# A transformer layer on eight cores: one trimmed score chunk, a safety bound taken one unit sooner, state increments summed in pairs, and a tail cut into halves

## The chip, the cores and the metric

The kernel runs on the eight cores of one Trainium2 chip, as one program on all of them. Each core works alone on its own rows; no data passes between cores. The metric is the device time in microseconds (us) of the slowest of the eight cores, as the median of several runs.

Each core has a matrix engine (TensorE, PE in the profile; its weight loads are PEld), a vector engine (VectorE, DVE), an activation engine (ScalarE, ACT), a general engine (GpSimd, POOL) and an engine that here only issues transfers (SyncE, SP). Matrix results land in PSUM, which has eight banks of 128 x 512 fp32.

## The reference

One layer with two sublayers on `x` of shape (2, 2048, 256), fp32. The attention sublayer has 16 heads of 16 channels and adds two results: a causal softmax attention `y`, and a second causal product `y2` over the residuals of the first.

```python
x = x + _layernorm(attn(_layernorm(x)))
x = x + _layernorm(ffn(_layernorm(x)))
# attn: v is the input itself, split in heads
attn_p = softmax(where(causal, (q @ k.T) * scale, -1e9)); y = attn_p @ v
e  = v[1:] - y[:-1]                       # residuals
qa = -leaky_relu(-q[1:] * scale, 0.02);  ka = sigmoid(0.02 * (x[:-1] @ W_k2) * scale)
y2 = tril(qa @ ka.T) @ e                  # one row later
return merge(y) @ W_proj + merge(y2) @ W_proj
# ffn: 256 -> 768 -> 256, integer weights / 127
h = silu(x @ Wg.T) * (x @ Wu.T);  return h @ Wd.T
```

## The kernel before

Each core holds one batch and one block of 512 query rows of the output, and all keys in front of it. The sequence is worked in five **stretches**: three of 512 rows (the blocks in front of the own block, whose residuals `e` the second product needs) and the own block as two halves of 256 rows. In each stretch the 16 heads are worked in four **groups** of four heads, so there are 20 groups, q = 0 to 19; the own halves are groups 12 to 15 and 16 to 19. A group runs over its key chunks of 128 in **units**: 3, 7 and 11 units a group in the first three stretches, 7 and 8 in the own halves, 144 in all (unit 0 to 143; group 4 begins at unit 12). In the own halves a unit holds two key chunks side by side (`PACK` is 2), 256 query columns each.

One unit on PE: `scores` of half 0 (two of the four heads) into two banks of `s_ps`, `values` of the unit two before (sums into `o_ps`), `scores` of half 1 into the two other banks, and then the **steps** that a table hangs on this unit. On ACT: two `exp` (L607), one for each half, from `s_ps` into `probs`. PE may write a half of `s_ps` again when ACT has read it, and ACT may read when PE has written, so with little buffering the two engines follow each other half by half. POOL zeroes what is above the diagonal (`affine_select`, L547).

The table (`schedule()`) gives each step a unit; every engine walks it in the same order. The steps that matter here:

- `S (n, s)`: projection of block n, part s (L1155), six matmuls of 512 columns. The last of block 1 is `S (1, 3)`, on unit 9. ACT and DVE split it in two fp16 parts, DVE takes the largest value (L726), and from the four largest values of a block a **bound** on the scores follows: DVE product (L769), `B (1)` on PE (L1250, unit 10), DVE `flag` (L781). PE loads the flag near the end of the last unit of the stretch, 11, and branches on it: with a large bound it would take another path, which these inputs do not take.
- `T (q)`: transposes of a group's attention sums; DVE then divides (`normalised`) and POOL subtracts from `v_next` (L556), which gives `e_padded`.
- `G (q)`, groups 0 to 11: the **increment** of the state that the second product carries on: four fp32 matmuls over the chunks, 64 stationary columns (`ka_tokens`) by 64 moving columns (`e_padded`), into half of a bank of `aux_ps` (L1264); DVE adds it to `state` (`added`). `G (0)` stands on unit 8, `G (1)` on 11, `G (2)` on 14, `G (3)` on 17, and the others on unit 6 of the group after.
- In the own halves `A`, `M`, `y`, `Y` make the second product from `state` and the chunks (L1278, L1264, L1175, L1178, L1284).

SP issues the transfers in a written order, among them the stores of the split projections to `parts_dram` and their way back as `k_stack` and `q_stack` (L422, L424). Group 4 begins when the four transfers of block 1 for its first two groups have landed.

**The tail** begins when the last `values` are done. Groups end with a projection (L1145) into `tail_ps`. PE then keeps itself busy with 38 matmuls that nobody reads (L1367) while DVE works through two layer norms with 256 rows as two tiles of 128: `normed` of the sums into `attended` (L887), `x1 = x_own + attended` on both tiles at once (L911), moments and a Newton chain of small operations, `normed` into `x1n` (L887). PE transposes `x1n` into one bank of `aux_ps` (step `N`, four transposes, L1293), ACT casts the bank to fp16 (`x1n_t_hi`, L671), DVE subtracts for the low part (`x1n_t_lo`, L925), and then PE makes the six hidden sums of the feed-forward (step `u`, L1185; eight matmuls each, gate before up). After the down projection (L1306) comes a third layer norm, the last add on DVE (L963) and one store of 256 KB (L516).

## Time and profile before

| | us |
|---|---|
| median of 3 runs | 384.21 (384.17 to 385.65) |
| the profiled execution, its own time | 384.6 |
| its span, slowest core (core 0) | 382.9 |
| spans of the eight cores | 379.5 to 382.9 |
| PE busy | 354.5 (93%) |
| ACT busy | 298.9 (78%) |
| DVE / POOL busy | 160.2 / 88.7 |
| share of the chain that ended last: PE / ACT / DVE | 78% / 9% / 6% |

The profiled execution is 0.4 us above the median of the runs, and its time is 1.7 us above its span. "Chain that ended last" is the work followed back from the last instruction, at each step to what released it. A busy share is an average over stretches with different limits, so the stretches are read one by one. "PEclk" is the clock that TensorE was granted, as a share of its upper level; 1.00 is 2.4 GHz and 0.50 is 1.2 GHz.

### The profile page before, as it was taken

To read this page: it belongs to the slowest core of one execution; us is meant where nothing else is said; L and a number is where in the kernel's file an instruction comes from. 1 tells how busy PE (TensorE), PEld (TensorE's weight loads), DVE (VectorE), ACT (ScalarE), POOL (GpSimd) and SP (SyncE) were. 2 spreads that over 40 slices of the span, in tenths; PEclk is the share of its full clock that TensorE was granted. 3 is DMA by queue.
4 is the path that set the end of the run, shared out by engine and by line. 5 is a ranking of instruction groups with operands and counts; after the bars stand their busy time and mean duration, and the time that the engine had idled before them with its cause. 6 is when DMAs were issued, how large, how long until landed. Compare 5 with 4: busy or idle time off the path is not lost.

```text
span 382.9 us, 9027 instructions; the slowest of 8 cores (379.5 to 382.9 us)
## 1 busy us (share of the span) xinstructions
PE 354.5 (93%) x3544; PEld 150.9 (39%) x3544; DVE 160.2 (42%) x456; ACT 298.9 (78%) x346; POOL 88.7 (23%) x186
## 2 busy tenths in 40 slices
PE   6879989999999999999999999999999999997982
PEld 2434334433323322233222345445454555544461
DVE  4686546453525225462070122222125644442735
ACT  2479767888899998889999998989988897793040
POOL 7305450512222040020302232210200132202010
PEclk9999998999999999999999999999999999999988
DMA  7856787215321201352042625021000000000000
GB/s 178 133 174 163 205 205 162 73 44 130 98 50 41 84 0 43 84 137 58 0 161 53 168 56 175 15 43 50 2 9 3 9 3 9 2 29 2 1 0 32
DMA packets 35398, 27.56 MB, mean 72 GB/s; under 512 B 11129, under 2 KB 34426, under 8 KB 35346
## 3 DMA queue, kind: packets, MB, share of 16 engines
q1 hardware_dynamic: 35354, 26.96, 27.9%
q8 instruction: 30, 0.49, 0.5%
q14 instruction: 14, 0.11, 0.1%
HBM read 16.46 MB, written 10.49 MB: 70 GB/s over the span
## 4 chain that ended last, share of the span: by engine, by line
PE 78%; ACT 9%; issue 6%; DVE 6%; POOL 0%; DVEq 0%; ACTq 0%; POOLq 0%
PE o_ps L1115 30%; PE s_ps L1098 20%; ACT probs L607 7%; PE aux_ps L1155 6%; PE s_ps L1313 3%; PE aux_ps L1264 3%; PE aux_ps L1255 2%; PE aux_ps L1167 2%; PE aux_ps L1185 2%; PE aux_ps L1306 1%; PE s_ps L1185 1%; PE aux_ps L1175 1%; PE aux_ps L1178 1%; PE aux_ps L1284 1%; PE aux_ps L1241 1%
## 5 line engine op out<-in xcount | busy, mean ns | idle before, releaser
L607 ACT ACTIVATE probs<-s_ps 128x1024 f32<-128x1024 f32 (+1 forms) x288 | 272.4, 990 | 36.6 <-PE s_ps L1098 32.0
L1115 PE MATMUL o_ps<-probs,v_and_one 128*32 128x256 f32 (+3 forms) x1728 | 147.7, 444 | 0.4 <-POOL probs L547 0.4
L1098 PE MATMUL s_ps<-q_stack,k_stack 52*128 52x256 f16 (+3 forms) x864 | 109.6, 306 | 10.4 <-ACT probs L607 6.8
L1098 PEld LDWEIGHTS s_ps<-q_stack,k_stack 52*128 52x128 f16 x864 | 31.8, 93 | 122.3 <-ACT probs L607 63.5
L547 POOL TENSOR_SCALAR_AFFINE_SELECT probs<-probs 128x256 f32<-128x256 f32 x128 | 50.1, 409 | 120.4 <-ACT probs L607 120.3
L1115 PEld LDWEIGHTS o_ps<-probs,v_and_one 128*32 128x32 f32 x1728 | 41.5, 109 | 43.4 <-issue 28.1
L556 POOL TENSOR_TENSOR e_padded<-v_next,y_padded 128x256 f32<-128x256 f32 (+1 forms) x20 | 12.7, 633 | 122.7 <-DVE y_padded L848 119.5
L1155 PE MATMUL aux_ps<-xn_t_parts,w_parts 128*128 128x512 f16 x96 | 24.6, 381 | 1.3 <-DVE xn_t_parts L975 1.0
L833 DVE COPY o_t<-o_ps 128x512 f32<-128x512 f32 (+1 forms) x20 | 11.6, 582 | 23.6 <-PE o_ps L1115 23.4
L741 DVE TENSOR_SCALAR parts_sb<-aux_ps 128x512 f16<-128x512 f32 x10 | 6.9, 692 | 32.6 <-PE aux_ps L1155 23.8
L840 DVE TENSOR_SCALAR inv_sum<-aux_ps 128x16 f32<-128x16 f32 (+1 forms) x20 | 3.4, 171 | 34.7 <-PE aux_ps L1255 34.7
L753 DVE SCALAR_TENSOR_TENSOR parts_sb<-aux_ps,parts_sb 128x512 f16<-128x512 f32 x18 | 12.4, 689 | 9.6 <-ACT parts_sb L635 9.3
L1013 DVE SCALAR_TENSOR_TENSOR local_products<-aux_ps,qa_unscale,before 128x512 f32<-128x512 f32 x16 | 12.0, 748 | 10.3 <-PE aux_ps L1278 10.1
L1313 PE MATMUL s_ps<-probs 128*128 128x512 bf16 x38 | 11.0, 458 | 3.1 <-DVE probs L1039 3.1
L671 ACT CAST x1n_t_hi<-aux_ps 128x512 f16<-128x512 f32 x2 | 1.2, 586 | 15.7 <-PE aux_ps L1293 15.7
L1264 PE MATMUL aux_ps<-e_padded,ka_tokens 128*64 128x64 f32 x128 | 12.0, 234 | 1.3 <-issue 1.3
L1167 PE MATMUL aux_ps<-w_parts,xn_t_parts 128*128 128x256 f16 x96 | 12.9, 274 | 0.2 <-DVE w_parts L982 0.2
L1155 PEld LDWEIGHTS aux_ps<-xn_t_parts,w_parts 128*128 128x128 f16 x96 | 7.5, 97 | 12.4 <-issue 3.8
L1255 PE MATMUL aux_ps<-ident_f,o_t 128*128 128x128 f32 x64 | 11.2, 287 | 0.6 <-DVE o_t L833 0.6
L1264 PEld LDWEIGHTS aux_ps<-e_padded,ka_tokens 128*64 128x64 f32 x128 | 9.3, 141 | 5.5 <-issue 5.5
L567 POOL TENSOR_TENSOR half_hidden_lo<-w_int,ka_tokens 128x256 f16<-128x256 f32 x9 | 6.0, 670 | 21.5 <-ACT ka_tokens L614 21.0
L1167 PEld LDWEIGHTS aux_ps<-w_parts,xn_t_parts 128*128 128x128 f16 x96 | 8.3, 98 | 4.6 <-issue 3.8
(158 smaller groups left out, 307.2 us busy)
## 6 DMA issues: line engine op xcount, KB each, us to landing
parts_dram<-parts_sb SPq DMA_DIRECT2D x20, 256.0 KB, 2.6
k_stack<-parts_dram SPq DMA_DIRECT2D x14, 192.0 KB, 3.8
q_stack<-parts_dram SPq DMA_DIRECT2D x14, 192.0 KB, 4.3
parts_dram<-parts_sb SPq DMA_DIRECT2D x20, 128.0 KB, 3.4
x_block<-in_x SPq DMA_DIRECT2D x4, 512.0 KB, 6.3
xn_dram<-xn_block SPq DMA_DIRECT2D x4, 512.0 KB, 4.3
v_next<-xn_dram SPq DMA_DIRECT2D x12, 128.0 KB, 3.1
ka_stack<-parts_dram SPq DMA_DIRECT2D x4, 192.0 KB, 4.1
```

The source lines that it names most:

```text
L547: nc.gpsimd.affine_select(tile, tile, [[0, 2], [1, P]], ALU.is_ge, fill=no_weight, base=0, channel_multiplier=-1).then_inc(masked, 1)
L556: nc.gpsimd.tensor_tensor(e[:, q % 2, 0:k, :, place(q)], vnext[:, q % 2, 0:k].rearrange("p i (j d) -> p i j d", d=D), y[:, q % 2, 0:k, :, ...
L607: nc.scalar.activation(pr[:, unit % PRING, half, :, t0:t1], s_ps[:, 2 * half:2 * half + 2, t0:t1], ACT.Exp, scale=exp_scale).then_inc(prob ...
L753: last = nc.vector.scalar_tensor_tensor(hi_lo[:, s, 1], src, scale, hi_lo[:, s, 0], ALU.mult, ALU.subtract).then_inc(lo_ready, 1)
L1013: nc.vector.scalar_tensor_tensor(am[:, q % 2, c], bank.rearrange("p (j t) -> p j t", j=HG), usc[:], before[:].unsqueeze(1).to_broadcast([P ...
L1098: last = nc.tensor.matmul(s_ps[:, 2 * half + odd, at + t0:at + LEN[q]], ks[of, pair, chunk * P:(chunk + 1) * P], qs[of, pair, OFF[q] + t0: ...
L1115: last = nc.tensor.matmul(o_ps[PAD * j:PAD * (j + 1), q % 2, t0:LEN[q]], va[:, chunk, v0:v0 + PAD], pr[:, unit % PRING, j // 2, j % 2, at ...
L1155: last = nc.tensor.matmul(bank, wparts[:, of_w, k, c0:c0 + P], xparts[:, k, of_x], start=(k == 0 and i == 0), stop=(k == KT - 1 and i == 2 ...
L1167: last = nc.tensor.matmul(out, xparts[:, k, of_x, tok], wparts[:, of_w, k, 0:C], start=(k == 0 and j == 0), stop=(k == KT - 1 and j == 2), ...
L1255: last = nc.tensor.transpose(bank[:, i * P:(i + 1) * P], ot[:, i * P:(i + 1) * P], idf[:])
L1264: last = nc.tensor.matmul(bank[half_of(q), r * CG:(r + 1) * CG], kan[:, n % 2, c0 + c, q % NG * CG:(q % NG + 1) * CG], e[:, q % 2, c, :, p ...
L1313: nc.tensor.matmul(s_ps[:, 1 + i % 3], pr[:, 0, 0, 0, 0:P].bitcast(BF16)[:, 0:P], pr[:, 0].rearrange("p a b t -> p (a b t)").bitcast(BF16) ...
```

## The change

**Trimmed last chunk.** In the last unit of each own group the second key chunk lies on the diagonal, so only the second 128 of its 256 queries see it. `chunks_of` now puts it 128 columns further left, `scores` computes only those 128 columns, and `exp` covers 384 columns a head instead of 512. The masks and `values` already worked on the visible columns only.

**Sooner bound.** `S (1, 3)` moves from unit 9 to unit 8.

**Paired increments.** `G` stays only for odd q and makes both increments of a pair: four matmuls of 128 stationary by 128 moving columns. Of the 128 x 128 result, two 64 x 64 blocks are used. `e_padded` gets 16 columns more, so that one access pattern reaches the even group's columns and the odd group's. DVE makes two operations after it instead of one after each. POOL's wait before it writes over a slot of `e_padded` is for the pair's `G`.

**Tail.** GpSimd adds tile 0 of `x1` and, at the end, tile 0 of the output, and DVE adds tile 1. The transposes `N` go into two banks, one for each half of the channels, tile 0 first; ACT and DVE make the high and low parts half by half, and the first hidden sum starts on the first half. `hidden_sums` takes channel halves as its outer loop everywhere. The last store is made in two of 128 rows. The matmuls that nobody reads are 36 instead of 38.

```diff
+EPART = TPB * HG * PAD + D
-WARM, KEEP_WARM = (26, 12), 38
+WARM, KEEP_WARM = (26, 12), 36
-    add(0, [(3, "X", (1, 0)), (3, "X", (1, 1)), (4, "S", (1, 0)), (5, "S", (1, 1)), (7, "S", (1, 2)), (9, "S", (1, 3)), (10, "B", (1,))])
+    add(0, [(3, "X", (1, 0)), (3, "X", (1, 1)), (4, "S", (1, 0)), (5, "S", (1, 1)), (7, "S", (1, 2)), (8, "S", (1, 3)), (10, "B", (1,))])
-            add(q + 1, [(3, "T", (q,)), (6, "G", (q,))])
+            add(q + 1, [(3, "T", (q,))] + [(6, "G", (q,))] * (q % 2))
...
             if PACK[q] > 1:
-                return [(k * LEN[q], PACK[q] * u + k) for k in range(PACK[q])]
+                return [(k * (P if u == UNITS[q] - 1 else LEN[q]), PACK[q] * u + k) for k in range(PACK[q])]
...
-                    t0, t1 = 0, PACK[q] * LEN[q]
-                    if PACK[q] == 1:
-                        t0 = min(at + first_query(q, chunk) for at, chunk in chunks_of(q, u))
+                    t0 = min(at + first_query(q, chunk) for at, chunk in chunks_of(q, u))
+                    t1 = max(at + LEN[q] for at, chunk in chunks_of(q, u))
...
-                for half in range(2):
-                    sp.wait_ge(out_ready, half + 1)
-                    sp.dma_start(rows(t["out"], half * HALF, HALF), x1n[:]).then_inc(out_stored, 16)
+                sp.wait_ge(out_ready, 1)
+                sp.dma_start(rows(t["out"], 0, HALF), x1n[:]).then_inc(out_stored, 16)
+                sp.wait_ge(out_first, 1)
+                sp.dma_start(rows(t["out"], HALF, P), x1n[:, 0:1]).then_inc(out_first_stored, 16)
+                sp.wait_ge(out_ready, 2)
+                sp.dma_start(rows(t["out"], HALF + P, P), x1n[:, 1:2]).then_inc(out_stored, 16)
...
+                        elif (name, args) == ("E", (NS - 1, 2)):
+                            pool.wait_ge(a_normed, CPH + 1)
+                            pool.wait_ge(own_in, 16)
+                            nc.gpsimd.tensor_tensor(x1[:, 0], x_own[:, CPH], a[:, 0], ALU.add).then_inc(x1_first, 1)
+                        elif (name, args) == ("Z", (NS - 1, 2)):
+                            pool.wait_ge(f_normed, CPH + 1)
+                            nc.gpsimd.tensor_tensor(x1n[:, 0], a[:, 0], x1[:, 0], ALU.add).then_inc(out_first, 1)
...
+                            if n == NS - 1:
+                                act.wait_ge(n_first_up, 1)
+                                nc.scalar.copy(xh[:, 0], last_x1[0]).then_inc(x1_hi, 1)
+                                step_up(act, name, *args)
+                                nc.scalar.copy(xh[:, 1], last_x1[1]).then_inc(x1_hi, 1)
...
+                    for p in (q - 1, q):
+                        sums = bank[half_of(p), p % 2 * CG:(p % 2 + 1) * CG]
+                        mine = run[half_of(p), p % NG]
+                        last = nc.vector.tensor_copy(mine, sums) if q < NG else nc.vector.tensor_tensor(mine, mine, sums, ALU.add)
...
+                        for k, sem in enumerate((xl_first, done)):
+                            dve.wait_ge(x1_hi, k + 2)
+                            nc.vector.tensor_tensor(xl[:, k], last_x1[k], xh[:, k], ALU.subtract).then_inc(sem, 1)
...
-                        t0 = first_query(q, chunk) if PACK[q] == 1 else 0
+                        t0 = first_query(q, chunk)
...
+                        if name == "G":
+                            for c in range(TPB):
+                                both = epair[:, :, c * HG * PAD:(c + 1) * HG * PAD].rearrange("p o (j d) -> p o j d", d=PAD)[:, :, :, 0:D]
+                                last = nc.tensor.matmul(bank[:, 0:2 * CG], kan[:, n % 2, c, (q % NG - 1) * CG:(q % NG + 1) * CG], both,
+                                                        start=(c == 0), stop=(c == TPB - 1), skip_group_check=True)
...
+                            for i in range(CPH):
+                                pe.wait_ge(x1n_ready, CPH + i + 1)
+                                for k in range(KT):
+                                    last = nc.tensor.transpose(last_x1[k][:, i * P:(i + 1) * P], x1n[:, i, k * P:(k + 1) * P], idf[:])
+                                    if i == CPH - 1 and k == 0:
+                                        last.then_inc(n_first_up, 1)
```

What stands on PE at the end of the first stretch, units 8 to 11 and the begin of unit 12. L1264 is `G`, L1155 `S`, L1255 `T`, L1250 `B`, L1098 `scores`, L1115 `values`; the numbers are places in PE's program. Before:

```order
48 L1098 MATMUL s_ps<-q_stack,k_stack 128x256 x2
49 L1098 MATMUL s_ps<-q_stack,k_stack 128x128 x2
50 L1264 MATMUL aux_ps<-e_padded,ka_tokens 64x64 x4
51 L1098 MATMUL s_ps<-q_stack,k_stack 128x512 x2
52 L1115 MATMUL o_ps<-probs,v_and_one 32x384 x4
53 L1098 MATMUL s_ps<-q_stack,k_stack 128x512 x2
54 L1155 MATMUL aux_ps<-xn_t_parts,w_parts 128x512 x6
55 L1255 MATMUL aux_ps<-ident_f,o_t 128x128 x4
56 L1098 MATMUL s_ps<-q_stack,k_stack 128x384 x2
```

Now, at the same place (lines of the changed kernel: L1191 is `S`, L1134 `scores`, L1151 `values`, L1297 `T`, L1307 the paired `G`, L1386 the load of the flag):

```order
49 L1134 MATMUL s_ps<-q_stack,k_stack 128x128 x2
50 L1191 MATMUL aux_ps<-xn_t_parts,w_parts 128x512 x6
51 L1134 MATMUL s_ps<-q_stack,k_stack 128x512 x2
52 L1151 MATMUL o_ps<-probs,v_and_one 32x384 x4
53 L1134 MATMUL s_ps<-q_stack,k_stack 128x512 x2
54 L1297 MATMUL aux_ps<-ident_f,o_t 128x128 x4
...
64 L1386 ISA x2
65 L1134 MATMUL s_ps<-q_stack,k_stack 128x256 x2
66 L1134 MATMUL s_ps<-q_stack,k_stack 128x128 x2
67 L1307 MATMUL aux_ps<-e_padded,ka_tokens 128x128 x4
68 L1438 COMPARE_AND_BRANCH
69 L1134 MATMUL s_ps<-q_stack,k_stack 128x512 x2
```

`S (1, 3)` stands where `G (0)` stood, and the paired `G (1)` behind the flag has four matmuls of 128 x 128.

What stands on PE in the tail, from the matmuls that nobody reads on. Before:

```order
669 L1367 MATMUL s_ps<-w_gate_sb 128x512 x38
670 L1293 MATMUL aux_ps<-ident_f,x1n 128x128 x4
671 L1185 MATMUL s_ps<-x1n_t_hi,w_gate_sb 128x256
672 L1185 MATMUL s_ps<-x1n_t_lo,w_gate_sb 128x256
673 L1185 MATMUL s_ps<-x1n_t_hi,w_gate_sb 128x256
674 L1185 MATMUL s_ps<-x1n_t_lo,w_gate_sb 128x256
675 L1185 MATMUL s_ps<-x1n_t_hi,w_up_sb 128x256
```

Now (L1423, L1342 and L1226 are the same three):

```order
676 L1423 MATMUL s_ps<-w_gate_sb 128x512 x36
677 L1342 MATMUL aux_ps<-ident_f,x1n 128x128
678 L1342 MATMUL o_ps<-ident_f,x1n 128x128
679 L1342 MATMUL aux_ps<-ident_f,x1n 128x128
680 L1342 MATMUL o_ps<-ident_f,x1n 128x128
681 L1226 MATMUL s_ps<-x1n_t_hi,w_gate_sb 128x256
682 L1226 MATMUL s_ps<-x1n_t_lo,w_gate_sb 128x256
683 L1226 MATMUL s_ps<-x1n_t_hi,w_up_sb 128x256
684 L1226 MATMUL s_ps<-x1n_t_lo,w_up_sb 128x256
```

The transposes alternate between two banks, and the first four matmuls of the first hidden sum need only the first channel half.

## Rows read from the trace of the kernel before

**Rows 1.** Spans and mean granted clock of cores 0 and 7

```profile
core 0: 382.9 us, clock 0.988
core 7: 382.0 us, clock 0.987
```

**Rows 2.** Core 0, one own half: busy time of each engine, granted clock, DMA share

```profile
212.00:286.00 74.00, 70.59 (x1016) 34.28 (x1016) 18.17 (x51) 67.36 (x71) 12.92 (x24) 1.00 0.24 66
```

**Rows 3.** Timeline, first stretch's end: start, us, engine, line, what [idle before <-releaser]

```profile
47.15 0.65 PE L1264 MATMUL aux_ps<-e_padded,ka_tokens 128*64 128x64 f32 x8 [0.75 <-issue]
...
49.15 1.47 PE L1155 MATMUL aux_ps<-xn_t_parts,w_parts 128*128 128x512 f16 x6
...
53.41 0.24 PE L1250 MATMUL aux_ps<-head_of_channel,peak_prod 128*1 128x8 f32 x4 [1.02 <-DVE peak_prod L769]
...
55.62 0.34 PE L1098 MATMUL s_ps<-q_stack,k_stack 52*128 52x256 f16 x4 [0.71 <-DVE flag L781]
...
55.90 1.04 PE L1264 MATMUL aux_ps<-e_padded,ka_tokens 128*64 128x64 f32 x8
...
56.87 0.61 PE L1098 MATMUL s_ps<-q_stack,k_stack 52*128 52x512 f16 x2
```

**Rows 4.** The last transfer that group 4 waits for: its issue and its landing

```profile
L424 SPq DMA_DIRECT2D q_stack<-parts_dram x1: 443/443/443, 49.8 to 49.8; - x1
...
DMA to landing us min/median/max: 5.2/5.2/5.2
```

**Rows 5.** Core 0, two stretches at the lower clock (columns as in rows 2)

```profile
56.00:59.40 3.40, 3.40 (x21) 1.17 (x22) 2.37 (x10) 1.84 (x2) 1.11 (x3) 0.50 0.31 84
366.60:370.10 3.50, 3.50 (x19) 2.51 (x18) 0.85 (x2) 1.06 (x3) 0.67 (x1) 0.51 0.00 0
```

**Rows 6.** Groups of instructions, shapes apart: exp of 512 and of 384 columns a head

```profile
L607 ACT ACTIVATE probs<-s_ps 128x1024 f32<-128x1024 f32 x240 | 235.2, 1025 | 29.4 <-PE s_ps L1098 25.7
...
L607 ACT ACTIVATE probs<-s_ps 128x768 f32<-128x768 f32 x48 | 38.1, 814 | 7.1 <-PE s_ps L1098 6.3
```

**Rows 7.** The chain that ended last, own half: start, us, what

```profile
223.50 0.61 PE aux_ps L1264 x8
...
238.75 0.64 PE aux_ps L1284 x4
...
240.71 0.34 PE s_ps L1098 x4
```

**Rows 8.** Timeline of the tail, from the unread matmuls to the first hidden sum

```profile
354.98 8.37 PE L1367 MATMUL s_ps<-w_gate_sb 128*128 128x512 f16 x38
...
359.07 0.69 DVE L911 TENSOR_TENSOR x<-x_own,attended 128x512 f32<-128x512 f32 x1
...
362.72 0.73 DVE L887 TENSOR_SCALAR x1n<-x,mv 128x256 f32<-128x256 f32 x2
...
363.60 0.63 PE L1293 MATMUL aux_ps<-ident_f,x1n 128*128 128x128 f32 x4 [0.26 <-DVE x1n L887]
364.27 0.59 ACT L671 CAST x1n_t_hi<-aux_ps 128x512 f16<-128x512 f32 x1 [15.69 <-PE aux_ps L1293]
364.98 0.69 DVE L925 TENSOR_TENSOR x1n_t_lo<-aux_ps,x1n_t_hi 128x512 f16<-128x512 f32 x1 [1.53 <-ACT x1n_t_hi L671]
365.73 0.10 PEld L1185 LDWEIGHTS s_ps<-x1n_t_hi,w_gate_sb 128*128 128x128 f16 x1 [1.74 <-DVE x1n_t_lo L925]
```

**Rows 9.** Timeline, hidden sums: what 128 x 256 costs on ACT, POOL and DVE

```profile
368.82 0.40 ACT L614 CAST ka_tokens<-w_int 128x256 f16<-128x256 f32 x1
...
369.30 0.67 POOL L567 TENSOR_TENSOR half_hidden_lo<-w_int,ka_tokens 128x256 f16<-128x256 f32 x1 [18.05 <-ACT ka_tokens L614]
...
374.23 0.42 DVE L949 TENSOR_TENSOR half_hidden_lo<-w_int,ka_tokens 128x256 f16<-128x256 f32 x1 [0.47 <-ACT ka_tokens L614]
```

**Rows 10.** The stores of the output: issues (ns), and time to landing

```profile
L516 SPq DMA_DIRECT2D out<-x1n x2: 377/378/378, 339.8 to 380.2; - x2
...
DMA to landing us min/median/max: 2.2/2.3/2.3
```

62 lines of the change are left out of this document (40 added, 22 removed).

## Prediction

> **What bounds the kernel now.** I read the spans of the cores first, then the busy time by stretch, then the chain that ended last, and the timeline where that chain waits. The time is that of the slowest core, and the cores are not alike: core 0 has 382.9 us and core 7 382.0, with mean clocks of 0.988 and 0.987 [rows 1]. In an own half PE works 70.59 us of 74.00 and ACT 67.36 [rows 2]: both are nearly full, PE sets the pace in units that carry a step and ACT in units that carry none. So work taken off PE counts where a step stands, and work taken off ACT counts only where none does. Waits that neither engine fills stand at two places: the end of the first stretch, where PE stands still 0.75, 1.02 and 0.71 us [rows 3], and the tail, where DVE, ACT and PE follow one another alone [rows 8]. At both TensorE then falls to half its clock: it is granted 0.50 from 56.0 to 59.4 us and 0.51 from 366.6 to 370.1 [rows 5]; both times it had stood idle just before.
>
> **The end of the first stretch.** `G (0)` goes from unit 8, and with it PE's wait of 0.75 us ahead of it, and `S (1, 3)` takes its place. It starts then at about 46.4 us (47.15 less 0.75) in place of 49.15 [rows 3]. From its start to the scores behind the flag there are 6.47 us now (55.62 less 49.15), and they hold the waits of 1.02 us for the bound's product and 0.71 us for the flag. At the old distance the scores would start at 52.9; but ACT's exps of unit 9 now queue behind the cast of `S`, so I take 53.3. Behind them stands `G (1)`, now as a pair. Its price: one increment holds the chain for 0.61 us, and two fp32 matmuls of 128 x 128 hold it for 0.64 [rows 7], so four cost 1.28, as much as two increments. That ends at 54.9. Group 4 then needs the last `q_stack` transfer, issued at 49.8 and landed 5.2 us later, at 55.0 [rows 4]. SP issues it ahead of everything that the change brings forward, so I keep 55.0, and the scores of group 4 start at 55.05 in place of 56.87 [rows 3]: **1.8 us** sooner. The bounds: nothing, if the transfer lands 1.8 us later because the stores of `S (1, 3)` now overlap it; and not over 1.9, since the landing stands in the way. What is late next is this transfer, not the flag.
>
> The 3.4 us at half clock behind it [rows 5] cost at most 1.7 us, half of them. In this time `G (1)` took 1.04 us in place of about 0.65 [rows 3]. Its cause, PE's 2.5 us of waits in 8.5, mostly goes, and ACT would set part of the pace there anyway: I take **0.9 us**, between 0 and 1.7.
>
> **The trim.** Eight groups have one trimmed unit. On PE, four score matmuls hold the chain for 0.34 us [rows 7]; two of them lose half of their columns, so the four lose between nothing and a quarter, 0.08. Their weights are still loaded, so I take 0.05. Sixteen halves make 0.8 us. On ACT, an exp falls from 1025 to 814 ns [rows 6], which is 0.21 us for each and 3.4 for 16. But the last unit of a group carries the step `Y` or `G`, PE is late there, and ACT has to wait: the shorter exp is hidden behind PE. The exception is the very last, where mask and `values` hang on it. So the trim is worth 0.8 + 0.2, **1.0 us**; bounds 0.2 and 4.2 (3.4 + 0.8).
>
> **The pairs.** PE does not work less: 1.28 us for a pair against 2 x 0.61 [rows 7]. The pair stands in one unit, though. Behind groups 3, 5, 7, 9 and 11 the step grows by 0.64 to 0.67, and most of the units that follow carry no step, so ACT starves and the time is lost: 5 x 0.64 is 3.2 us. Behind groups 2, 4, 6, 8 and 10 a step of 0.61 goes, but there ACT takes over after some 0.4 to 0.5; I take 0.48, which gives back 2.4. Net **0.8 us lost**, an estimate between 0.2 (all 0.61 given back) and 3.2 (nothing). DVE's two operations instead of one each hide behind PE.
>
> **The tail to the first hidden sum.** DVE's add falls from 0.69 us for both tiles [rows 8] to 0.42 for one [rows 9], while POOL adds the other in 0.67 [rows 9] and may start half a microsecond sooner, when the first tile is normalised: 0.27 gained if POOL ends in time. The two unread matmuls less end the row of them at 362.9 instead of 363.3 (8.37 us for 38 [rows 8]), ahead of `x1n`, so they hide. Now transposes, cast and subtraction follow one another whole: they begin at 363.60, and the first weights of the hidden sums are loaded at 365.73 [rows 8]. After the change tile 0 is transposed while DVE makes tile 1 of `x1n`. Tile 1's first half is transposed about 0.1 us after DVE, the latency of one transpose is about 0.28 (a quarter of the work of the 0.63, and its drain), the cast of a half takes 0.40 and the subtraction 0.42 [rows 9], with some 0.2 us between engines as now. From `x1n` (362.72 + 0.73 - 0.27, 363.18) that makes 364.6: **1.1 us** sooner. The second half is ready 0.4 us later, when the first four matmuls end, about 0.1 each: it does not stop PE. Bounds: 0.8 if POOL gives nothing, 1.2 at best.
>
> The Trainium skill, SBUF — State Buffer, section Who interferes with whom, has a rule against POOL's part: a VectorE instruction with two SBUF inputs and a GpSimd instruction that reads SBUF exclude each other for their whole length. By it DVE's add waits until POOL's ends, the 0.27 goes, and the time would be 379.5 in place of 379.1; no row here has two such operations of any length side by side.
>
> The 3.5 us at 0.51 [rows 5] begin 0.9 us after the hidden sums start, behind 2.4 us (363.3 to 365.7) in which PE made four transposes and nothing else [rows 8]. After the change the gap behind the unread matmuls is about 1.7 us (362.9 to 364.6) with the transposes in it, against 2.4. I take it that TensorE then keeps its upper level: **1.7 us**, half of the stretch; bounds 0 and 1.7.
>
> **The last store.** POOL's tile is ready about as early as DVE's, SP issues two stores of 0.38 us each [rows 10], and the second leaves near 380.1, about when the one store left (380.2). It has half the data; the whole took 2.3 us to land. I take **0.4 us**; bounds 0 and 0.6.
>
> **The sum.** On core 0: 1.8 + 0.9 + 1.0 - 0.8 + 1.1 + 1.7 + 0.4 = 6.1, from 382.9 to 376.8. But the slowest of eight counts. Core 7 loses its clock early too [rows 1], at a place that the change doesn't touch; I leave it without the 0.9 and with two thirds of the 1.8, so 4.6 less than 382.0, 377.4. For a core that keeps some low stretch elsewhere I add 0.4: 377.8. The profiled execution stands 1.7 us above its span and 0.4 above the median, so 377.8 + 1.3 gives **379.1 us**.
>
> **The rivals.** First, TensorE's clock falls in the tail on some core all the same. For it: the gap stays, and four transposes are little work. Against: it is shorter. Price 1.7: 380.8. Second, the sooner bound brings nothing, because the transfer into `q_stack` lands later or the flag hangs on ACT: the 1.8 and 0.9 go, 381.8. For it: the transfers are dense there and the landing already stands 0.05 us ahead. Third, the lock between POOL and DVE, as a mechanism of this kernel: DVE's add of 0.42 us starts when POOL's 0.67 ends, the 0.27 goes, and 0.1 at the last add: 379.5. Fourth, on the other side: the paired increment. If its matmuls, whose moving columns lie in runs of 16 in two places, stream worse than those of 128 x 128 in rows 7, each pair behind groups 3 to 11 loses more. To end slower than before by over 0.5% (386.1) five pairs must cost 7.0 us more, 1.4 each, so 2.7 us a pair in place of 1.28. The increments of now have runs of 16 as well and cost 0.61, so I give it little.
>
> **How the numbers follow.** My forecast 0.45, the lock 0.15 (within 0.4 us of it), the clock 0.22, no sooner bound 0.13, slow pairs 0.05 (0.03 of it slower). Half a per cent is 1.9 us, about what a measurement of this kernel can tell from no change. All but the last end more than 1.9 us below 384.2: faster 0.90, the same 0.07, slower 0.03. The range takes in the clock and most of the lost bound: 377.6 to 382.0, the lower end for a core set that loses no clock at all.
>
> **What would show it.** At the end of the first stretch no wait ahead of an increment, the flag's scores near 53.3 us, group 4 at 55 to 55.5 and released by `q_stack`. A paired increment of 1.3 us in the chain, and ACT idle behind it for 0.6 us more. Trimmed exps of 0.81 us, and PE, not ACT, in the chain at the ends of groups. In the tail the first hidden sum 1.1 us sooner after the projection, and a granted clock of 1.00 in it on all cores. Wrong would be a chain through ACT at the ends of groups (the trim is then worth up to 3.4), a `q_stack` wait over 1 us, or a low clock in the tail.

## Result and profile after

| | before | after |
|---|---|---|
| median of the first comparison, us | 384.28 | 379.92 |
| its ratio, 95% interval | | 0.988 (0.985 to 0.991) |
| median of a second comparison on another chip, us | 385.36 | 381.65 |
| its ratio, 95% interval | | 0.990 (0.986 to 0.993) |
| profiled execution, own time | 384.6 | 380.1 |
| its slowest span | 382.9 | 376.4 |
| own time less slowest span | 1.7 | 3.7 |

The change made the kernel 1.0 to 1.2% faster; the forecast was 379.1 us with a range of 377.6 to 382.0. One of the four executions behind 379.92 stands at 403.78 us with the cores of a die at a lower clock, and the ratios and means of spans in this document leave such executions out: the other three took 379.26 to 380.14. The last line of the table was not forecast: the slowest span fell by 6.5 us and the time by only 4.4 to 4.5, since what lies behind the span grew from 1.7 us to between 3.3 and 3.7, in every one of the three and in the profiled one.

The spans of the cores (after; before in [rows 1]):

```profile
core 0: 376.1 us, clock 0.993
...
core 2: 376.4 us, clock 0.997
...
core 7: 376.0 us, clock 0.993
```

The end of the first stretch on core 0, to be held against [rows 3] (TensorE alone; start, us, what, idle time before):

```profile
46.62 1.47 PE L1191 MATMUL aux_ps<-xn_t_parts,w_parts 128*128 128x512 f16 x6
...
51.36 0.24 PE L1292 MATMUL aux_ps<-head_of_channel,peak_prod 128*1 128x8 f32 x4
...
53.78 0.34 PE L1134 MATMUL s_ps<-q_stack,k_stack 52*128 52x256 f16 x4 [0.91 <-ACT probs L626]
54.05 1.16 PE L1307 MATMUL aux_ps<-e_padded,ka_tokens 128*128 128x128 f32 x8
55.15 0.39 PE L1134 MATMUL s_ps<-q_stack,k_stack 52*128 52x512 f16 x2
```

`S (1, 3)` starts at 46.62 and the waits ahead of `G (0)` and of the bound's product are gone. What is left is 0.91 us at the flag's place and the pair of `G (1)`, which holds the chain from 54.05 to 55.15, 1.10 us. Group 4 starts at 55.15 in place of 56.87. The releaser named at the flag's place is an exp that had ended, and VectorE had written the flag at 52.39. The time goes into TensorE's load of the flag (duration in ns, start in us):

```profile
L1386 PEldq TENSOR_LOAD <-flag x1: 963/963/963, 52.4 to 52.4; - x1
```

In the kernel before, the same load took 0.31 us.

The tail on core 2, from the unread matmuls to the first hidden sum, to be held against [rows 8]:

```profile
351.13 7.93 PE L1423 MATMUL s_ps<-w_gate_sb 128*128 128x512 f16 x36
...
354.81 0.72 POOL L610 TENSOR_TENSOR x<-x_own,attended 128x256 f32<-128x256 f32 x1 [7.42 <-DVE attended L913]
355.22 0.60 DVE L938 TENSOR_TENSOR x<-x_own,attended 128x256 f32<-128x256 f32 x1
...
358.77 0.73 DVE L913 TENSOR_SCALAR x1n<-x,mv 128x256 f32<-128x256 f32 x2
...
359.58 0.31 PE L1342 MATMUL aux_ps<-ident_f,x1n 128*128 128x128 f32 x1
...
359.93 0.37 ACT L691 CAST x1n_t_hi<-aux_ps 128x256 f16<-128x256 f32 x1 [15.20 <-PE aux_ps L1342]
360.20 0.38 ACT L693 CAST x1n_t_hi<-o_ps 128x256 f16<-128x256 f32 x1
360.40 0.42 DVE L956 TENSOR_TENSOR x1n_t_lo<-aux_ps,x1n_t_hi 128x256 f16<-128x256 f32 x1 [0.90 <-ACT x1n_t_hi L691]
...
360.88 0.28 PE L1226 MATMUL s_ps<-x1n_t_hi,w_gate_sb 128*128 128x256 f16 x1 [0.88 <-DVE x1n_t_lo L956]
```

The halves work as planned: the second cast overlaps the first subtraction. The unread matmuls end at 359.06, so the gap ahead of the hidden sums is 1.8 us. But VectorE's add of one tile takes 0.60 us, not the 0.42 of [rows 9]. The same holds at the very end of core 2, with SyncE's two stores behind it:

```profile
372.44 0.72 POOL L613 TENSOR_TENSOR x1n<-attended,x 128x256 f32<-128x256 f32 x1 [4.67 <-DVE attended L913]
372.96 0.48 DVE L999 TENSOR_TENSOR x1n<-attended,x 128x256 f32<-128x256 f32 x1
373.19 0.36 SPq L525 DMA_DIRECT2D out<-x1n  x1
373.59 0.43 SPq L527 DMA_DIRECT2D out<-x1n  x1
```

Both times VectorE ends 0.28 to 0.29 us behind GpSimd, though it starts 0.41 and 0.52 us behind it; at the end it is 0.28 on all eight cores.

The two stretches of [rows 5] on core 0 (stretch, its length, busy time and operations of each engine, granted clock, DMA share, GB/s):

```profile
55.00:58.50 3.50, 3.50 (x34) 1.73 (x37) 2.79 (x13) 2.35 (x3) 0.77 (x2) 1.00 0.63 173
360.90:366.30 5.40, 5.40 (x52) 4.85 (x50) 2.75 (x7) 3.43 (x11) 1.34 (x2) 1.00 0.00 0
```

Both now run at the upper level. Cut at the same events on all cores, the two traces compare like this (us; mean of eight cores, smallest and largest in brackets; "exp 12" is the start of the first exp of unit 12, group 4's first):

| stretch | before | after | term of the forecast |
|---|---|---|---|
| exp 6 to exp 12 | 16.47 (15.50-18.69) | 14.61 (14.17-15.05) | bound 1.8 |
| exp 12 to end of the last exp | 289.14 (288.67-290.69) | 287.26 (287.25-287.27) | clock 0.9, trim 1.0, pairs -0.8 |
| to the last projection's end | 8.08 | 8.08 | |
| to the first hidden sum | 10.59 | 9.59 | 1.1 |
| hidden sums | 6.25 (5.41-7.08) | 5.41 (5.41-5.41) | clock 1.7 |
| down product | 2.62 | 2.62 | |
| to the end of VectorE's last add | 4.73 | 4.52 | together with |
| to the end of the span | 2.75 | 2.85 | the store: 0.4 |

Stretches whose smallest and largest value agree within 0.02 us can carry a verdict of 0.1 us; the kernel's time, the largest of eight cores, can't.

The stretch behind the span: the DMA row of ten us from just behind VectorE's last add, in 40 slices of 0.25 us, and the packets of the queue that fetches instructions. First the kernel before (core 0, from 380.2), then after (core 2, from 373.5).

```profile
GB/s 0 33 0 106 348 352 238 4 0 0 0 33 0 0 0 0 0 0 0 0 0 0 0 0 0 0 0 0 0 0 0 0 0 0 0 0 0 0 0 0
...
q14 instruction: 2, 0.02, 0.5%
```

```profile
GB/s 0 33 242 242 270 250 16 25 4 0 0 0 0 33 0 0 0 0 0 0 0 0 0 33 0 0 0 0 0 0 0 0 0 0 0 0 0 0 0 0
...
q14 instruction: 3, 0.02, 0.9%
```

The large numbers are the output's store. The lone 33s are single fetches of 8 KB: two before, in slices 2 and 12, three after, in slices 2, 14 and 24, 2.3 to 2.9 us from one start to the next. The last of the three starts at 379.3 us, 2.9 us behind the end of the span, and nothing else moves then. It is so on all eight cores of both traces, and the first always starts 0.3 to 0.6 us behind VectorE's last add. VectorE's program is four nested branches, each with a body for the case with maxima behind the fast one. Its way out of them has records in the trace: VectorE takes its last branch at 372.99 on core 2, while the last add runs, and the instruction that closes its block of the program starts at 376.07, with one fetch in between. That is still inside the span, which ends at 376.41. The second fetch starts 0.9 us behind this closing instruction and the third 2.4 us behind the second.

### The profile page after: what moved, and what is told of

Same layout as the page of the kernel before. It is cut to its first block, busy times and chain, and to the rows that moved or that the text cites. A ratio compares the mean times of both kernels' runs of the same rounds, so it can differ in the third digit from the quotient of the medians.

```text
span 376.4 us, 8929 instructions; the slowest of 8 cores (374.4 to 376.4 us)
## 1 busy us (share of the span) xinstructions
PE 349.8 (93%) x3494; PEld 148.9 (40%) x3494; DVE 160.9 (43%) x457; ACT 294.5 (78%) x347; POOL 90.5 (24%) x188
## 4 chain that ended last, share of the span: by engine, by line
PE 76%; ACT 10%; issue 7%; DVE 5%; POOL 0%; ACTq 0%; DVEq 0%; POOLq 0%
PE o_ps L1151 29%; PE s_ps L1134 19%; ACT probs L626 8%; PE aux_ps L1191 6%; PE s_ps L1369 3%; PE aux_ps L1297 3%; PE aux_ps L1203 2%; PE aux_ps L1307 2%; PE aux_ps L1226 2%; PE aux_ps L1362 1%; PE aux_ps L1211 1%; PE aux_ps L1214 1%; PE aux_ps L1331 1%; PE aux_ps L1283 1%; PE s_ps L1226 1%
## 5 line engine op out<-in xcount | busy, mean ns | idle before, releaser
L626 ACT ACTIVATE probs<-s_ps 128x1024 f32<-128x1024 f32 (+1 forms) x288 | 268.1, 978 | 36.5 <-PE s_ps L1134 33.2
L1151 PE MATMUL o_ps<-probs,v_and_one 128*32 128x256 f32 (+3 forms) x1728 | 147.0, 442 | 0.2 <-POOL probs L559 0.2
L1134 PE MATMUL s_ps<-q_stack,k_stack 52*128 52x256 f16 (+3 forms) x864 | 108.1, 303 | 11.2 <-ACT probs L626 7.6
L1134 PEld LDWEIGHTS s_ps<-q_stack,k_stack 52*128 52x128 f16 x864 | 31.8, 93 | 123.7 <-ACT probs L626 68.6
L1151 PEld LDWEIGHTS o_ps<-probs,v_and_one 128*32 128x32 f32 x1728 | 41.5, 108 | 42.6 <-issue 27.3
L1191 PE MATMUL aux_ps<-xn_t_parts,w_parts 128*128 128x512 f16 x96 | 24.7, 381 | 1.3 <-DVE xn_t_parts L1011 1.0
L1191 PEld LDWEIGHTS aux_ps<-xn_t_parts,w_parts 128*128 128x128 f16 x96 | 7.5, 97 | 12.4 <-issue 3.7
L1297 PE MATMUL aux_ps<-ident_f,o_t 128*128 128x128 f32 x64 | 11.2, 288 | 0.6 <-DVE o_t L858 0.6
L654 ACT CAST parts_sb<-aux_ps 128x512 f16<-128x512 f32 x8 | 4.7, 586 | 6.1 <-PE aux_ps L1191 6.1
L751 DVE TENSOR_REDUCE peak<-parts_sb 128x1 f32<-128x512 f16 x12 | 8.2, 686 | 1.7
```

The costliest lines, as they stand in the source:

```text
L626: nc.scalar.activation(pr[:, unit % PRING, half, :, t0:t1], s_ps[:, 2 * half:2 * half + 2, t0:t1], ACT.Exp, scale=exp_scale).then_inc(prob ...
L1134: last = nc.tensor.matmul(s_ps[:, 2 * half + odd, at + t0:at + LEN[q]], ks[of, pair, chunk * P:(chunk + 1) * P], qs[of, pair, OFF[q] + t0: ...
L1151: last = nc.tensor.matmul(o_ps[PAD * j:PAD * (j + 1), q % 2, t0:LEN[q]], va[:, chunk, v0:v0 + PAD], pr[:, unit % PRING, j // 2, j % 2, at ...
L1191: last = nc.tensor.matmul(bank, wparts[:, of_w, k, c0:c0 + P], xparts[:, k, of_x], start=(k == 0 and i == 0), stop=(k == KT - 1 and i == 2 ...
L1297: last = nc.tensor.transpose(bank[:, i * P:(i + 1) * P], ot[:, i * P:(i + 1) * P], idf[:])
```

## The experiments

**The way out of the branches (e1).** The four bodies are put in one place:

```diff
-with dve.If(slow < 1):
-    after = groups_of(n, True)
-    attention(n + 1, after) if n < OWN else tail()
-with dve.Else():
-    all_with_maxima(n)
+with dve.If(slow < 1):
+    after = groups_of(n, True)
+    dve.reg_mov(stretches, n + 1)
+    attention(n + 1, after) if n < OWN else tail()
+with dve.If_lt(stretches, NQ):
+    for n in range(NQ):
+        with dve.If_lt(stretches, n + 1):
+            maxima(n); groups_of(n, False)
+    tail()
```

(The lines are written in short, with the names of the steps.) The part from `If_lt` on stands behind all four. The same for TensorE.

> The changed kernel with the branches of VectorE and TensorE written so that the four branch bodies for the case with maxima lie in one place behind the four fast stretches, to be left with one jump in place of four. The work and its order are the same. Theory E: the time beyond the span, 3.3 to 3.7 us after the change against 1.7 before it, comes from VectorE's way out of the four nested branches, which fetches instructions three times, 2.5 us apart, behind its last add. Then the span stays at 376.4 us (375.9 to 376.6), at most one or two fetches follow VectorE's last add, and the time falls by 1.6 to 2.2 us, to 377.7 to 378.3. Rival S: the time beyond the span comes from SyncE's second store for the last two tiles and its wait. Then nothing changes: 379.9 us, 3.4 us beyond the span. Rival N: neither, it is the spread of the runs; then the kernel reads 379.3 to 380.2.

Measured: two fetches on all eight cores, and 1.69 to 1.85 us beyond the span in place of 3.30 to 3.74. The row of core 4 from 373.5:

```profile
GB/s 0 0 319 205 82 356 78 25 16 0 0 0 0 33 0 0 0 0 0 0 0 0 0 0 0 0 0 0 0 0 0 0 0 0 0 0 0 0 0 0
...
q14 instruction: 2, 0.02, 0.8%
```

(One fetch stands alone, the other lies under the store in slice 3.) So the number of theory E came, 1.7 us: with the branches in one place the third fetch is gone. Its mechanism did not. From VectorE's last branch to the closing instruction of its block it takes 2.8 to 3.2 us in the 40 core profiles of this study with nested branches and 2.8 to 3.3 in the 72 with branches in one place, inside the span and with one fetch in it both times, so the way out did not get shorter. The fetch that went is the one behind the end of the block.

The time of this run, 379.43 us, is still not the 378.0 expected: the slowest span averaged 377.7, against 376.2 in the first comparison, and the kernel before read 384.9 on this chip instead of 384.3. Its ratio is 0.987 (0.983 to 0.990). The chip is not the whole reason, as the nested kernel of e3 has 377.0 on the same one. What the edit may cost shows at the start: a low clock near 26 to 27 us stands on 12 of 48 core profiles with branches in one place (without the matmuls of e10), and on 2 of 40 with nested ones. Nine of the 12 are from a chip that ran no nested kernel, and whether the branches are the cause was not tested.

**The same in the kernel before (e2).**

> The kernel before with the same rewriting of the branches. Theory E: before the change two fetches followed VectorE's last add and the last ended 0.5 us behind the span, so little hung on them: the time falls by 0 to 0.6 us, to 383.7 to 384.3, with the span as before at 382 to 383. Rival S: no change, 384.3. Rival F (the fetches set the end in both kernels): the time falls by 1.5 us or more, to below 382.8.

Measured: 384.98 against 384.92 us, ratio 1.001 (0.998 to 1.004), 1.67 to 1.78 us beyond the span, two fetches as before. So nested branches alone are no loss; in the program as changed they are. Over all kernels of this study three fetches go with 3.2 to 3.7 us beyond the span and two with 1.7 to 1.9, without exception. On one core of this run the second fetch starts 0.3 us ahead of the span's end, on another 0.4 behind it, but in all 112 core profiles it starts 0.56 to 0.88 us behind the closing instruction of VectorE's block. That VectorE is the engine that fetches rests on this; the queue bears no engine's name.

**Single increments (e3).** `added`, the matmuls of `G` and their places as before the change. The diff shows the line of the table alone.

```diff
-add(q + 1, [(3, "T", (q,))] + [(6, "G", (q,))] * (q % 2))
+add(q + 1, [(3, "T", (q,)), (6, "G", (q,))])
```

> The changed kernel with an increment for each group again, the matmuls and VectorE's sums as before the change and at the old units; all other edits stay. The prediction's theory: pairs lose 0.8 us, so the span falls from 376.4 to about 375.6. Rival, from the trace after the change (a pair holds the chain for 1.09 us, not 1.28): pairs gain 0.3 us, so the span rises to about 376.7; the increment of group 0 back on unit 8 in front of the bound may cost up to 0.75 more, 377.4. The time itself also hangs on how many fetches follow VectorE's last add, which a change of the code's length can move by one (2.4 us), so the theories are told apart by the spans.

Measured: from exp 12 to the last exp 287.60 us on all cores (287.59 to 287.61), 0.34 more than with pairs. The pairs gain, they don't lose. Unit by unit on core 0, each of the five units with a pair loses 0.48 us, 2.4 in all, and the units from which an even group's increment went gain 0.3 to 0.7 each, 2.75 in all. From exp 6 to exp 12 the single kind took 15.36 us on average (14.61 with pairs), with `G (0)` back on unit 8 ahead of the bound. A single increment in group 7's place:

```profile
68.31 0.68 PE L1306 MATMUL aux_ps<-e_padded,ka_tokens 128*64 128x64 f32 x8
```

It holds the chain for 0.61 us as in [rows 7]; a pair holds it for 1.10, not 1.28. The time, 380.05 us (ratio 0.987), can't tell this apart.

**The bound back on unit 9 (e4).**

```diff
-(7, "S", (1, 2)), (8, "S", (1, 3)), (10, "B", (1,))
+(7, "S", (1, 2)), (9, "S", (1, 3)), (10, "B", (1,))
```

> The changed kernel with the fourth projection of the second stretch on unit 9 again, where it stood before the change; the increment of group 0 stays away from unit 8. The prediction's theory: the sooner bound is worth 1.8 us and the clock behind it 0.9, so the span rises from 376.4 to 378.2 to 379.1, and a low clock shows near 56 us on some cores. Rival A: the gain came from the increment that left unit 8, not from the place of the projection: the span rises by under 0.5, to at most 376.9, group 4 at 55.5 to 56.0 us. Rival B: the transfer into q_stack sets the start of group 4 either way: no change.

Measured: 383.04 us, ratio 0.995 (0.992 to 0.998); from exp 6 to exp 12 17.16 us on average, with a low clock between 47 and 56 us on six of eight cores. Undisturbed cores took 15.5. The two waits are back (core 0), and the clock behind them (core 7, columns as above):

```profile
52.50 0.24 PE L1292 MATMUL aux_ps<-head_of_channel,peak_prod 128*1 128x8 f32 x4 [1.02 <-DVE peak_prod L794]
...
55.06 0.34 PE L1134 MATMUL s_ps<-q_stack,k_stack 52*128 52x256 f16 x4 [1.05 <-issue]
```

```profile
54.80:58.20 3.40, 3.40 (x18) 1.64 (x17) 1.87 (x7) 1.68 (x2) 0.94 (x3) 0.50 0.61 172
```

So the place of this projection carries most of the gain: against the 14.76 of e1 on the same chip it is 2.4 us with the clock, and 0.7 on undisturbed cores. Rival A has a part too: in e3, also on this chip, where `G (0)` is back on unit 8 and the projection stays, the stretch takes 0.6 more than in e1.

**A longer gap in the tail (e5).** `KEEP_WARM` 32 in place of 36, on the kernel of e1.

> The changed kernel with the branches in one place (as in the first experiment), and with 32 unread matmuls in the tail in place of 36. They end 0.9 us sooner, so TensorE's gap between them and the hidden sums grows from 1.8 to 2.7 us; it was 2.4 before the change. The work that everything waits for is the same. The prediction's theory: the longer gap costs the clock. Then the low clock comes back in the hidden sums on about half of the cores or more (9 of 16 before the change, 0 of 32 with the new tail), these cores take 7.1 us from the first hidden sum to the last in place of 5.4, and the span of the slowest core rises by 1 to 1.7 us against the first experiment. Rival: the transposes by halves, spread over the gap, keep the clock, not the gap's length: 5.4 us on all cores, and no change.

Measured: two of eight cores fall to the lower clock in the hidden sums and take 7.08 us for them; the others 5.41. Core 1 against core 4:

```profile
361.80:365.20 3.40, 3.40 (x17) 2.40 (x18) 0.62 (x2) 0.38 (x1) 0.00 (x0) 0.50 0.00 0
...
360.50:363.90 3.40, 3.40 (x33) 3.04 (x32) 1.20 (x4) 1.74 (x5) 0.67 (x1) 1.00 0.00 0
```

In the same 3.4 us core 1 starts 17 matmuls and core 4 33. With 36 unread matmuls none of 88 core profiles in this study fell there; before the change 9 of 16 did. So the length of the gap matters, but two of eight is fewer than expected, and the halves may have a part in it; how much was not separated. The time is 380.64 us (ratio 0.990), and the slowest span averaged 379.2, on the chip where e6 and e7, with 36 unread matmuls, have 379.0 and 378.8: the cost of the two cores does not show in the slowest span.

**VectorE adds both tiles (e6).** GpSimd's first add is taken back. The diff shows VectorE's line alone.

```diff
-mine = slice(1, CPH) if tail else slice(0, CPH)
+mine = slice(0, CPH)
```

> The kernel of the first experiment with the residual of both tiles added by VectorE ahead of the second norm, as before the change; GpSimd adds only at the very end. The prediction's term: GpSimd's part is worth 0.27 us, so from the last projection to the first hidden sum 9.86 us go by in place of 9.59. Rival, the lock: VectorE's add ends 0.28 us behind GpSimd's in the trace after the change and takes 0.60 us, not 0.42, so little was gained: 9.68 us, that is 0.09 lost by the undoing. Rival, GpSimd's part costs: under 9.55. The kernel's time can't tell these apart; the stretch can, and it is the same on all cores of a run within 0.02 us.

Measured: 9.68 us from the projection to the first hidden sum on every core (9.67 to 9.69). GpSimd's part is worth 0.09 us, not 0.27, as the rival foresaw, which took it from the same trace (0.69 less 0.60). That the lock is the cause is inferred from the ends of the two adds; no run separates it. VectorE's add of both tiles then:

```profile
354.48 0.69 DVE L935 TENSOR_TENSOR x<-x_own,attended 128x512 f32<-128x512 f32 x1
```

**One store at the end (e7).**

```diff
-sp.dma_start(rows(t["out"], HALF, P), x1n[:, 0:1]).then_inc(out_first_stored, 16)
+sp.wait_ge(out_ready, 2)
+sp.dma_start(rows(t["out"], HALF, HALF), x1n[:]).then_inc(out_stored, 16)
```

> The kernel of the first experiment with one store of both last tiles behind both adds, in place of two stores of one tile each. The prediction's term for the last store, with GpSimd's add, was 0.4 us. If it was the split of the store, then from VectorE's last add to the end of the span 3.1 to 3.2 us go by in place of 2.8, and the span rises by 0.3. Rival: the second issue behind the first takes back what the smaller transfer gives; then the same within 0.1, and GpSimd's add alone brought the 0.27 us that the trace shows. On the time beyond the span: Theory E (VectorE's way out) leaves it at 1.8 us; Rival S (SyncE's second store) brings it below 1.7.

Measured: 2.84 us from VectorE's last add to the span's end, against 2.95 in e1 and 2.85 after the change: splitting the store gave nothing. Beyond the span 1.72 to 1.82 us, as in e1, so rival S falls too.

**Stores ahead in SyncE's queue (e8).**

```diff
 store_xn(n + 1)
+for s in (0, 1): store_parts(n + 1, s)
 load_next(NG * n); load_next(NG * n + 1)
-for s in (0, 1): store_parts(n + 1, s)
```

The edit holds for the first stretch alone (n = 0).

> The kernel of the first experiment with one edit in the order of SyncE's queue: in the first stretch the stores of the first two projections of the second stretch go out ahead of the loads of v_next, which wait some 6 us for the store of the normalised block. The prediction said that the last transfer into q_stack, landed at 55.0 us, sets the start of group 4. If it does, the transfers into k_stack and q_stack leave some 3 us sooner on all cores, and group 4's first exp comes at 53.7 to 54.4 us on every core (VectorE's flag and the paired increment of group 1 in front of it then set it), where it stands between 54.3 and 55.9 now; the slowest core's span falls by 0.8 to 1.5 us, to about 375.2 in the profiled run. Rival: the flag and the paired increment set it on the slow cores too; then under 0.3 us.

Measured: mixed. The q_stack transfers leave at 45.4 to 48.5 us (47.4 to 49.8 after the change), and five cores go from exp 9 to exp 12 in 6.3 to 6.9 us. Three take 7.9 to 8.1. On core 1 (who waits for what: us, times, longest):

```profile
POOL e_padded L570 <- DMA v_next<-xn_dram: 5.2, 1, 5.2
...
PE o_ps L1154 <- POOL probs L561: 1.7, 1, 1.7
```

GpSimd waits longer for `v_next`, its masks queue behind that wait, and `values` wait for the masks. The time, 380.39 us, is 0.4 to 0.5 us below those of e6 (380.83) and e7 (380.89) on the same chip, too little to call it a gain.

**The changed kernel once more (e9).**

> The changed kernel itself once more, beside three variants on the same chip, since its time so far comes from another call. Expected: 379.3 to 380.8 us, 3.3 to 3.7 us beyond the span of the slowest core, three fetches behind VectorE's last add, no low clock in the hidden sums.

Measured: 381.65 us, over what was expected; 3.35 to 3.59 us beyond the span and three fetches, as expected. Three of eight cores have lost their clock in the first stretch's end, which none had in the first trace (core 3):

```profile
56.70:60.10 3.40, 3.40 (x18) 1.43 (x19) 0.74 (x6) 2.05 (x2) 0.00 (x0) 0.50 0.68 185
```

All three follow an idle TensorE: core 4 waited 2.6 us for GpSimd's masks, and cores 3 and 6 waited 1.15 and 1.66 us for `q_stack`, whose last transfer landed at 56.19 and 56.23 (core 6):

```profile
53.50 1.16 PE L1307 MATMUL aux_ps<-e_padded,ka_tokens 128*128 128x128 f32 x8
56.32 0.39 PE L1134 MATMUL s_ps<-q_stack,k_stack 52*128 52x512 f16 x2 [1.66 <-issue]
```

A `q_stack` wait over 1 us is what the forecast named as a sign of being wrong. So the change makes this fall rare there, 6 of 56 core profiles of kernels with this order against 6 of 16 before, and doesn't end it.

**Unread matmuls at the start (e10).** Seven matmuls into a bank of `o_ps` that nobody reads yet, behind the first bound's product, on the kernel of e1.

> The kernel of the first experiment (branches in one place) with seven unread matmuls of 128 x 512, 0.22 us each, in TensorE's wait of 1.8 us ahead of the first scores. In 10 of 40 core profiles of the variants so far a low clock follows this wait at 26 to 27 us, and such cores take 15.4 to 16.0 us from the first exp to that of unit 6 in place of 14.4. Theory: idle time ahead of it costs the clock here too. Then no core shows a low stretch before 30 us, all take 14.4, and the slowest core of a run, which is often one of these, gains 0.5 to 1.2 us on average: 378.3 to 379.2 us, 0.7 to 1.7 below the changed kernel in the same call with 1.7 of it from the branches. Rival: the low clock comes all the same, or the matmuls delay the first scores; then the time stays at that of the first experiment, 379.4.

Measured: they fill the wait and delay nothing (core 0):

```profile
23.95 1.46 PE L1382 MATMUL o_ps<-probs 128*128 128x512 bf16 x6 [0.16 <-issue]
25.58 0.61 PE L1135 MATMUL s_ps<-q_stack,k_stack 52*128 52x512 f16 x4 [0.17 <-issue]
```

No core of the three kernels with them fell there: 0 of 24, against 12 of 48 of the other kernels with branches in one place and 2 of 40 with nested ones. All take 14.25 to 14.40 us from exp 0 to exp 6. But the slowest span averaged 378.1 us, the same as in e9. The time, 380.23 us, is 1.4 below e9's, about what the branches give. So the clock behaved as expected, and the gain in the slowest core did not show.

**The order of SyncE's queue, done whole (e11).** `store_xn`, the stores of the parts, `v_next`, the stacks, and the load of the next `x` block last, with the matmuls of e10.

```diff
-load_x(2); store_xn(1); load_next(0); load_next(1)
-store_parts(1, 0); store_parts(1, 1); stack(1, 0); stack(1, 1)
+store_xn(1); store_parts(1, 0); store_parts(1, 1)
+load_next(0); load_next(1); stack(1, 0); stack(1, 1); load_x(2)
```

(The first pass of SyncE's loop, written out.)

> The kernel with the seven unread matmuls and with another order of SyncE's queue in the first stretch: the store of the normalised block first, then the stores of the first two projections, the loads of v_next, the stacks, and only then the load of the next x block, which shared the store's way. In the experiment with the stores ahead four of eight cores reached group 4 6.3 us after unit 9, as the prediction's reading of the q_stack transfer wants (7.0 to 7.6 before), but three took 7.9 because v_next landed later and GpSimd's masks queue behind its wait for it. If that reading holds, here all cores take 6.2 to 6.6 us from unit 9 to group 4 and GpSimd waits under 2 us for v_next; the slowest core falls by 0.5 to 1.2 us more. Rival: the next x block comes too late or the dense transfers only move the wait; then no gain.

Measured: 377.69 us, ratio 0.982 (0.978 to 0.987). From exp 9 to exp 12 all cores take 6.27 to 6.59 us; GpSimd still waits 2.3 to 3.2 us for `v_next`, not under 2 as expected, but `values` wait 0.3 us at most. The slowest span fell to 376.5 on average. On core 0 the flag's wait and the pair are what is left:

```profile
53.06 0.34 PE L1139 MATMUL s_ps<-q_stack,k_stack 52*128 52x256 f16 x4 [0.38 <-ACT probs L630]
53.33 1.16 PE L1312 MATMUL aux_ps<-e_padded,ka_tokens 128*128 128x128 f32 x8
54.42 0.39 PE L1139 MATMUL s_ps<-q_stack,k_stack 52*128 52x512 f16 x2
```

**All of it (e12).**

```diff
-(7, "S", (1, 2)), (8, "S", (1, 3)), (10, "B", (1,))
+(6, "S", (1, 2)), (7, "S", (1, 3)), (9, "B", (1,))
-[(5, "G", (q,))] * (q % 2)
+[(7 if q == 1 else 5, "G", (q,))] * (q % 2)
```

> The kernel of the run before with the rest of what the end of the first stretch waits for moved too: the last two projections of the second stretch on units 6 and 7 and the bound on unit 9, one unit sooner each, and the paired increment of group 1 on unit 13, behind the first scores of group 4. The trace after the change shows 0.9 us of wait for the flag and 1.1 us of the paired increment ahead of group 4. Theory: both go, so group 4's first exp comes 4.8 to 5.6 us after that of unit 9, 1 to 1.7 sooner than with the order alone, and the time falls to 376.5 to 378. Rival A: the transfer into q_stack lands too late and takes their place; then under 0.5 us. Rival B: the increment costs the same on unit 13, where TensorE sets the pace; then only the flag's 0.5 to 0.9 us come.

Measured: **377.16 us, ratio 0.978 (0.975 to 0.981)**, beside 381.65 and 0.990 (0.986 to 0.993) for the changed kernel on the same chip: the best version, 1.2% below it. From exp 9 to exp 12 5.49 to 5.55 us on seven cores. The flag's wait is gone, and so is the pair ahead of group 4 (core 3):

```profile
50.33 0.24 PE L1297 MATMUL aux_ps<-head_of_channel,peak_prod 128*1 128x8 f32 x4
...
53.60 0.34 PE L1139 MATMUL s_ps<-q_stack,k_stack 52*128 52x256 f16 x4
54.19 0.39 PE L1139 MATMUL s_ps<-q_stack,k_stack 52*128 52x512 f16 x2 [0.24 <-ACT probs L630]
```

But from exp 12 to the last exp 287.77 us go by in place of 287.26: of the 0.72 gained from exp 6 to exp 12 against e11, 0.51 is given back. That is what rival B said of the increment; its reason, that TensorE sets the pace on unit 13, was not tested apart.

## Why the forecast was right, and where its steps were not

The time lay in the range and 0.8 us above the number, and part of that is luck. Two misses of opposite sign hide in it: the slowest span came out 1.4 us lower than the 377.8 forecast, and what lies behind the span 2.0 to 2.4 us longer than the 1.3 that was added. In the second comparison the slowest span averaged 378.1, and the time stood 2.55 us above the number, 0.35 inside the upper end of the range.

- **The sooner bound: right in kind; on core 0 its size came by two errors that cancel.** Group 4 started 1.72 us sooner on core 0, by 1.8 forecast. But the flag's scores came at 53.78, not 53.3, since the load of the flag took 0.96 us, and the pair took 1.10, not 1.28. Its end at 55.15 set group 4, while the transfer that the forecast reckoned with had landed at 54.76. "What is late next is this transfer, not the flag" holds on four cores of the trace after (2, 3, 4 and 7: group 4 starts 0.09 us behind the landing); on the other four the end of the pair sets it. On cores with no low clock in this stretch, exp 6 to exp 12 fell from 15.75 us (10 cores, with e2) to 15.0 over all 51 such cores of kernels with this order, and by 1.0 between kernels of one chip (15.62 to 14.61 and 15.83 to 14.76). e11, which sends the transfer sooner, brings all cores to 13.9 to 14.3.
- **The clock behind it: right on core 0, but not for good.** 288.67 us is the undisturbed stretch before; core 0 took 289.55, so 0.88 by 0.9 forecast. e9 shows that the fall still comes at times.
- **The trim: right, in its place too.** 288.67 less 287.60 (e3) is 1.07 us, by 1.0 forecast. Each of the first seven own groups gains 0.10 to 0.11 us and the last one 0.32, 0.27 of it in the very last unit.
- **The pairs: wrong, by 1.1 us.** 0.34 gained, not 0.8 lost. The mis-sized term is the pair's hold: 1.28 was taken from two fp32 matmuls of 128 x 128 in [rows 7], and it is 1.10, so less than two singles of 0.61. The two parts of the sum were right in kind: 2.4 us lost behind the odd groups by 3.2 forecast, and 2.75 given back behind the even ones by 2.4.
- **The tail to the first hidden sum: 1.00 by 1.1.** In it GpSimd's add was taken as 0.27 and is 0.09 (e6), nearer to the nothing of the third rival, though not by its mechanism: VectorE's add does not start when GpSimd's ends. It starts 0.41 us behind GpSimd's start and takes 0.60 us, where 0.42 was reckoned, so it ends 0.28 us behind GpSimd. The rule of the Trainium skill, SBUF — State Buffer, section Who interferes with whom, is that a VectorE instruction with two SBUF inputs and a GpSimd instruction that reads SBUF exclude each other. The trace agrees in that VectorE's add ends behind GpSimd's at both places, but the 0.28 us left behind it are less than the 0.42 that the add was reckoned at, so by the records the two are not apart for their whole length.
- **The clock in the tail: right.** 7.08 us became 5.41 on the cores that fell, 1.67 by 1.7; the first rival did not occur.
- **The last store: 0.1 to 0.2 by 0.4.** VectorE's shorter last part gives 0.21. From there to the end of the span it is 2.85 us instead of 2.75, within the spread of the cores (2.58 to 2.99), and 2.84 with one store (e7): the split brings nothing.
- **Beyond the span: the step that failed.** "The profiled execution stands 1.7 us above its span" was carried over as a constant, and it became 3.3 to 3.7. What the runs show in its place is one more fetch of instructions behind the end of VectorE's block, worth 1.7 us (e1, e9). It hangs on how the code is laid out: nested branches in the kernel before have two fetches, the same branches in the changed kernel three, and branches in one place two in both. Whether it is the nesting or the length and place of the code that decides was not separated, and e1 moved TensorE's branches with VectorE's (TensorE's last branch takes 3.2 to 3.8 us nested and 3.3 to 3.9 in one place). For the way out itself, which lies inside the span, the Trainium skill has a rule (Runtime: NRT & Kernel Launch, section Instruction fetch mechanics): a taken branch to a target outside the pages held forces a fetch before the engine can go on. The trace agrees, with one fetch in the 2.8 to 3.3 us between VectorE's last branch and the end of its block; no run shows that the later fetches come from a branch.

## What to carry to other kernels

The end of the span is not the end of the time: take own time less span for every run, and where it differs, look for instruction fetches behind the last operation; a change in the layout of the code can bring one more or one less, 1.7 us here. Cut a trace at the same events on all cores: stretches that repeat within 0.02 us settle terms of 0.1 us that the largest of eight cores can't. And ahead of a stretch that waits for a transfer, look first at what the queue issued, and waited for, before it.

## What was not expected of the hardware

- Two fp32 matmul records of a paired increment (128 x 128, moving columns in runs of 16) hold the chain for 0.275 us, while two of 64 x 64 (64 stationary by 64 moving columns) hold it for 0.153; four times the products for 1.8 times the time.
- One and the same program has cores that start their first exp at 25.0 and at 27.0 us, and cores that lose their clock at 26, at 50 to 57 and at 365 us, on different cores in each trace; nearly all such stretches last 3.4 us (one, before the change on core 3, 6.8) and cost 1.4 to 1.7 us where TensorE sets the pace. With 0.16 us gaps in place of 1.8 at the start none came in 24 core profiles.
